# Self attention from split halves by 32-row matmuls, with one pool of six PSUM banks

## The diff under test

In self attention the stacking matmuls and their copies go. Maxima (`mo`) and scores (`so`) are made from the split halves where they lie: head j of a group is on 32 rows, and its products are three matmuls of 32 rows each, summed in PSUM; the four heads go to four PSUM banks, one after the other. The maximum is transposed for all four heads at once (`to`), kept in a tile of its own and subtracted by a fourth matmul of two rows. Cross attention keeps the stacked form. The pool has six banks, the two of the scores among them, and the feed-forward part takes two of these as its own. The string of the order is new throughout, and so is the choice between VectorE and GpSimd for the low parts (GpSimd has 13 of 16 context chunks where it had 7). The scratch tile of rope shares memory with a slice of the modulated input.

```diff
-WORK_BANKS, Y_BANKS = 4, (2, 3)
+WORK_BANKS, Y_BANKS, U_BANKS = 6, (2, 3), (4, 5)
 HS = 4
 LAG = 2
 CONSTS, ACT_CONSTS = 9, 9
 MOD_PHASES = (0, 1, 2, 3, 5)
 RB_ROWS = (2, 3, 4, 5)
-SEL = {("K", "lo"): 0, ("K", "hi"): 2, ("Q", "hi"): 3, ("Q", "lo"): 4}
+SEL = {"hi": 0, "lo": 1}
+OWN, CROSS = (0, 3), (1, 4)
...
+                self.u_held[e[1]] = [last.get(b) for b in U_BANKS]
             if e[0] == "dn" and e[2] == 0:
-                in_ffn = True
                 self.banks[e] = list(Y_BANKS)
-            elif e[0] in ("x", "ctx", "f", "fc", "k", "t", "v", "vc", "gate", "m") or (e[0] == "y" and e[2] == 0):
-                wide = 2 if e[0] in ("v", "y") else 1
-                self.banks[e] = [b for b in oldest if not (in_ffn and b in Y_BANKS)][:wide]
+            elif e[0] in ("x", "ctx", "f", "fc", "k", "t", "v", "vc", "gate", "m", "s", "mo", "to", "so") or (e[0] == "y" and e[2] == 0):
+                wide = 2 if e[0] in ("v", "y") else HG if e[0] in ("mo", "so") else 1
+                self.banks[e] = [b for b in oldest if not (in_ffn and b in Y_BANKS + U_BANKS)][:wide]
...
-        selector = sb("selector", [P, HG * 7 * HD], F32R)
+        selector = sb("selector", [P, HG * 4 * HD], F32R)
+        minus = sb("minus", [P, TP], F32R)
...
-        fa, fs = sb("fa", [P, 2, N]), sb("fs", [P, N])
+        fa, fs = sb("fa", [P, 2, N]), xm[:, 0, :]
...
-        kst = last_stack[:, 0:2 * HG * N].rearrange("p (a h n) -> p a h n", a=2, h=HG)
         qst = sb("qst", [P, 2, HG, N], F32R)
+        halves = qst.rearrange("p a h n -> p (a h n)").rearrange("p (u b n) -> p u b n", u=4, b=2)
+        shift = sb("shift", [P, 2, N], F32R)
 
...
-        ps_s = psum("ps_s", [P, 2, 512])
         ps_o_all = psum("ps_o", [P, 2, 512])
         ps_o, ps_sum = ps_o_all[:, 0, 0:N], ps_o_all[:, 1, 0:N]
-        ps_u = [ps_s[:, 0, 0:N], ps_s[:, 1, 0:N], ps_o, ps_sum]
+        ps_u = [wk[:, U_BANKS[0], 0:N], wk[:, U_BANKS[1], 0:N], ps_o, ps_sum]
...
+        def split_heads(e):
+
+            own = halves[:, kept(*e[1:4])] if e[1] in OWN else src[:, unit(e)]
+            return own[:, 0, :], own[:, 1, :]
+
+        def kept(p, g, kd):
+
+            return (2 * g + (kd == "Q")) % 4
+
...
+                elif kind == "mo":
+
+                    _, p, g = e
+                    pe.wait_ge(s.f_lo, at("f_lo", ("h", p, g, "Q")))
+                    keys, queries = halves[:, kept(p, g, "K")], halves[:, kept(p, g, "Q")]
+                    to = [bank(e, j) for j in range(HG)]
+                    for q in range(TT):
+                        for n_, (a, b) in enumerate(((0, 0), (0, 1), (1, 0))):
+                            for j in range(HG):
+                                rows = slice(HD * j, HD * (j + 1))
+                                mm = pe.matmul(to[j][0:TP, q * N:(q + 1) * N], queries[rows, a, q * TP:(q + 1) * TP], keys[rows, b, :],
+                                               start=(n_ == 0), stop=(n_ == 2))
+                                if q == TT - 1 and n_ == 2:
+                                    mm.then_inc(s.own_max_full, 1)
+                elif kind == "to":
+
+                    _, p, g = e
+                    pe.wait_ge(s.own_m_ready, at("own_m_ready", ("mo", p, g)))
+                    to = bank(e)
+                    for q in range(TT):
+                        mm = pe.matmul(to[:, q * TP:(q + 1) * TP], own_mhl[:, q].rearrange("p h n -> p (h n)"), ident_bf[0:TP, 0:TP], start=True, stop=True)
+                    mm.then_inc(s.own_shift_full, 1)
+                elif kind == "so":
+
+                    _, p, g = e
+                    if nth[e] == 0:
+                        pe.wait_ge(s.act_const, 5)
+                    pe.wait_ge(s.own_shift_free, at("own_shift_free", ("to", p, g)))
+                    keys, queries, down = halves[:, kept(p, g, "K")], halves[:, kept(p, g, "Q")], shift[:, g % 2]
+                    to = [bank(e, j) for j in range(HG)]
+                    for k in range(TT):
+                        for n_, (a, b) in enumerate(((0, 0), (1, 0), (0, 1))):
+                            for j in range(HG):
+                                rows = slice(HD * j, HD * (j + 1))
+                                pe.matmul(to[j][0:TP, k * N:(k + 1) * N], keys[rows, a, k * TP:(k + 1) * TP], queries[rows, b, :], start=(n_ == 0), stop=False)
+                        for j in range(HG):
+                            rows = slice(HD * j, HD * j + 2)
+                            mm = pe.matmul(to[j][0:TP, k * N:(k + 1) * N], minus[rows, :], down[rows, :], start=False, stop=True)
+                            if k == TT - 1:
+                                mm.then_inc(s.own_s_full, 1)
...
-                    two = ago(e, 2)
-                    if two:
-                        pe.wait_ge(s.s_free, at("s_free", two))
+                    to = bank(e)
                     for k in range(2):
                         kt = 2 * c + k
-                        mm = pe.matmul(ps_s[0:kp, b, k * N:(k + 1) * N], keys[0:STACKM, g % (3 if cross else 2), j, kt * kp:(kt + 1) * kp], qst[0:STACKM, g % 2, j, :],
+                        mm = pe.matmul(to[0:CP, k * N:(k + 1) * N], kstc[0:STACKM, g % 3, j, kt * CP:(kt + 1) * CP], qst[0:STACKM, g % 2, j, :],
                                        start=True, stop=True)
                     mm.then_inc(s.s_full, 1)
...
+                elif kind == "mo":
+                    _, p, g = e
+                    for j in range(HG):
+                        dve.wait_ge(s.own_max_full, at("own_max_full", e, j))
+                        dve.tensor_reduce(mx[:, j, :], wk[0:TP, plan.banks[e][j], 0:2 * N].rearrange("p (a n) -> p a n", a=2), AX.X, ALU.max).then_inc(s.own_max_free, 1)
+                    dve.wait_ge(s.own_max_free, at("own_max_free", e))
+                    last = ago(e, 1)
+                    if last:
+                        dve.wait_ge(s.own_shift_full, at("own_shift_full", ("to",) + last[1:]))
+                    tops = mx[:].rearrange("p h q -> p q h")
+                    dve.tensor_copy(own_mhl[:, :, :, 0], tops).then_inc(s.own_m_top, 1)
+                    dve.wait_ge(s.own_m_top, at("own_m_top", e))
+                    dve.tensor_tensor(own_mhl[:, :, :, 1], tops, own_mhl[:, :, :, 0], ALU.subtract).then_inc(s.own_m_ready, 1)
...
+                    if e[1] in OWN and e[2] >= 2:
+                        act.wait_ge(s.own_s_full, at("own_s_full", ("so", e[1], e[2] - 2)))
+                    elif e[1] in CROSS and e[2] >= 2:
+                        act.wait_ge(s.k_full, at("k_full", ("k", e[1], e[2] - 2, "Q", 1)))
+                    act.activation(split_heads(e)[0], fa[:, unit(e), :], ACT.Copy).then_inc(s.f_hi, 1)
...
+                elif kind == "to":
+                    _, p, g = e
+                    act.wait_ge(s.own_shift_full, at("own_shift_full", e))
+                    act.activation(shift[:, g % 2, :], wk[:, plan.banks[e][0], 0:N], ACT.Copy).then_inc(s.own_shift_free, 1)
...
+                elif kind == "so":
+                    _, p, g = e
+                    earlier = ago(("a", p, g, 0), 2)
+                    if earlier:
+                        act.wait_ge(s.av_done, at("av_done", earlier))
+                    for j in range(HG):
+                        act.wait_ge(s.own_s_full, at("own_s_full", e, j))
+                        act.activation(probs(p, g, 0)[:, j, :, :], wk[0:TP, plan.banks[e][j], 0:2 * N].rearrange("p (a n) -> p a n", a=2),
+                                       ACT.Exp, scale=SCALE).then_inc(s.own_s_free, 1)
```

More of the change, by code:

```diff
@@ L156, in events_by_kind @@
         vc=[(layer, i) for layer in layers for i in range(CT)], ln=tiles, nrm=tiles, x=tiles, rb=[(p,) for p in RB_ROWS], f=projections, h=projections,
-        k=[e + (i,) for e in projections for i in range(2)], v=[(p,) for p in own],
-        m=[(p, g, u) for p, g in groups for u in range(4 * HG if p in cross else HG)], t=[(p, g, half) for p, g in groups for half in range(2)],
-        s=[e + (j,) for e in ctx_tiles for j in range(HG)], a=ctx_tiles,
+        k=[(p, g, "Q", i) for p, g in groups if p in cross for i in range(2)], v=[(p,) for p in own],
+        mo=[e for e in groups if e[0] in own], to=[e for e in groups if e[0] in own], so=[e for e in groups if e[0] in own],
+        m=[(p, g, u) for p, g in groups if p in cross for u in range(4 * HG)], t=[(p, g, half) for p, g in groups if p in cross for half in range(2)],
+        s=[e + (j,) for e in ctx_tiles if e[0] in cross for j in range(HG)], a=ctx_tiles,
         o=groups, d=groups,
@@ L246, in __init__ @@
         self.m_ready = new("m_ready")
+        self.own_max_full = new("own_max_full")
+        self.own_max_free = new("own_max_free")
+        self.own_m_top = new("own_m_top")
+        self.own_m_ready = new("own_m_ready")
+        self.own_shift_full = new("own_shift_full")
+        self.own_shift_free = new("own_shift_free")
+        self.own_s_full = new("own_s_full")
+        self.own_s_free = new("own_s_free")
```

(64 more changed lines are left out.)

58 lines of the change are left out of this document (26 added, 32 removed).

## What the kernel has to compute

```python
# layer 0; layer 1 is the same without rope, with other modulation, biases and gates
q, k, v = jnp.split(_adaln(x, cond, ln1_w, ln1_b) @ qkv_w.T, 3, axis=-1)
q, k = _rope(heads(q)), _rope(heads(k))                    # heads: (224, 16, 32)
w = jax.nn.softmax(jnp.einsum('bqhd,bkhd->bhqk', q, k) * 32 ** -0.5, axis=-1)
x = x + jnp.einsum('bhqk,bkhd->bqhd', w, heads(v)).reshape(B, L, 512) @ sa_out_w.T
x = x + cross_attention(_adaln(x, cond, ln2_w, ln2_b), ctx) @ ca_out_w.T   # 750 keys, the same form
h = jax.nn.gelu(_adaln(x, cond, ln3_w, ln3_b) @ ffn_w1.T + ffn_b1, approximate=False)
x = x + (h @ ffn_w2.T + ffn_b2)                            # 2048 hidden
```

## Baseline

| what | us |
|---|---|
| time, median of 3 runs (467.6 to 469.47) | 469.12 |
| profiled execution, span of the slowest core | 465.7 |
| spans of the eight cores | 458.9 to 465.7 |
| TensorE busy, matmuls | 418.4 (90%) |
| VectorE busy | 343.6 (74%) |
| ScalarE busy | 266.8 (57%) |
| GpSimd busy | 128.1 (28%) |

### One profiled run, no edit

The page is one execution under the profiler, slowest core; times in us unless marked ns, Lnnn a source line. Parts: engine busy times, 40 slices in busy tenths (PEclk is TensorE's granted clock), DMA queues, the critical chain, the costliest instruction groups (busy, mean ns, idle before and its releaser), DMA issues.

```text
span 465.7 us, 9126 instructions; the slowest of 8 cores (458.9 to 465.7 us)
## 1 busy us (share of the span) xinstructions
PE 418.4 (90%) x3248; PEld 341.4 (73%) x3248; DVE 343.6 (74%) x758; ACT 266.8 (57%) x544; POOL 128.1 (28%) x138
## 2 busy tenths in 40 slices
PE   2989778988589999989999999999999999969995
PEld 1868677865378776569988788887887775659884
DVE  0787988998698888698764677787778895444555
ACT  8434533595246656547565586874567565336661
POOL 2341512022422010132235530015252000345661
PEclk9999957999775999899999999999999998959999
DMA  8778569475743241035887966625532700025761
GB/s 189 208 203 233 150 172 246 108 194 141 167 133 118 48 99 24 2 86 129 219 230 209 213 195 183 177 75 161 141 114 67 202 11 1 4 66 116 200 180 39
DMA packets 32902, 63.47 MB, mean 136 GB/s; under 512 B 4205, under 2 KB 4205, under 8 KB 32859
## 3 DMA queue, kind: packets, MB, share of 16 engines
q1 hardware_dynamic: 32859, 62.90, 51.7%
HBM read 54.74 MB, written 3.53 MB: 125 GB/s over the span
## 4 chain that ended last, share of the span: by engine, by line
PE 58%; DVE 18%; DMA 8%; ACT 5%; issue 4%; POOL 3%; SPq 2%; DVEq 0%; ACTq 0%
PE wk L66 7%; PE wk L68 7%; PE wk L67 7%; PE ps_s L797 6%; PE ps_o L817 5%; PE wk L767 5%; PE ps_o L820 5%; DMA sb_raw<-main 4%; DMA sb_craw<-ctxw 4%; PE wk L702 3%; DVE sb_raw L870 2%; PE ps_s L66 2%; PE ps_s L67 2%; PE ps_s L68 2%; DVE sb_xm L1017 2%
## 5 line engine op out<-in xcount | busy, mean ns | idle before, releaser
L1221 POOL TENSOR_TENSOR sb_w_lo_parts<-sb_raw,sb_w_hi_parts 128x512 fp32r<-128x512 f32 x63 | 83.6, 1339 | 148.1 <-ACT sb_w_hi_parts L1081 148.0
L1081 ACT ACTIVATE sb_w_hi_parts<-sb_raw 128x512 fp32r<-128x512 f32 x112 | 67.6, 628 | 35.6 <-DMA sb_raw<-main 30.3
L1165 ACT ACTIVATE sb_pt<-ps_s 125x448 f32<-125x448 f32 (+1 forms) x128 | 63.6, 542 | 39.4 <-PE ps_s L797 37.7
L996 DVE TENSOR_REDUCE sb_mx<-wk 112x1 f32<-112x376 f32 x128 | 61.5, 542 | 9.6 <-PE wk L767 9.2
L797 PE MATMUL ps_s<-sb_qst,sb_kstc 98*125 98x224 f32 (+1 forms) x256 | 47.3, 296 | 4.0 <-ACT sb_pt L1165 3.2
L797 PEld LDWEIGHTS ps_s<-sb_qst,sb_kstc 98*125 98x125 f32 (+1 forms) x256 | 36.6, 190 | 15.9 <-issue 6.2
L875 DVE TENSOR_TENSOR sb_w_lo_parts<-sb_raw,sb_w_hi_parts 128x512 fp32r<-128x512 f32 x49 | 36.7, 760 | 7.5 <-ACT sb_w_hi_parts L1081 6.7
L1039 DVE TENSOR_TENSOR sb_qst<-sb_xm,sb_qst 128x224 fp32r<-128x224 f32 x32 | 19.5, 610 | 30.3 <-ACT sb_qst L1186 30.3
L870 DVE CUSTOM_DVE_ANT_0 sb_raw<-sb_raw,sb_cond_row 128x512 f32<-128x512 f32 x48 | 36.4, 789 | 4.5 <-DMA sb_raw<-main 4.5
L767 PE MATMUL wk<-sb_kstc,sb_qst 96*112 96x376 f32 x128 | 37.7, 380 | 2.2 <-DVE sb_mx L996 0.7
L820 PE MATMUL ps_o<-sb_pt,sb_ones 125*32 125x224 f32 (+1 forms) x512 | 37.6, 366 | 0.0
(11 more groups left out here) (144 smaller groups left out, 1078.8 us busy)
## 6 DMA issues: line engine op xcount, KB each, us to landing
sb_raw<-main SPq DMA_DIRECT2D x160, 256.0 KB, 4.0
sb_kstc<-sb_srck SPq DMA_DIRECT2D x48, 93.8 KB, 3.3
sb_kstc<-kflat SPq DMA_DIRECT2D x12, 375.0 KB, 6.5
sb_craw<-ctxw SPq DMA_DIRECT2D x16, 256.0 KB, 3.6
kflat<-sb_srck SPq DMA_DIRECT2D x4, 750.0 KB, 5.6
sb_row_bias<-rows SPq DMA_DIRECT2D x4, 224.0 KB, 5.5
sb_ctx_raw<-ctx SPq DMA_DIRECT2D x1, 672.0 KB, 9.4
sb_ctx_raw<-ctx SPq DMA_DIRECT2D x1, 448.0 KB, 7.3
```

The source lines that it names most:

```text
L996: dve.tensor_reduce(mx2[:, u // 4, u // 2 % 2, u % 2:u % 2 + 1], wk[0:TP, b, 0:HALF], AX.X, ALU.max).then_inc(s.max_free, 1)
L1081: act.activation(split_chunk(c)[0], raw[:, i % RAW, :], ACT.Copy).then_inc(s.w_hi, 1)
L1165: act.activation(probs(p, g, c)[:, j, :, :], ps_s[0:kp, nth[e] % 2, 0:2 * N].rearrange("p (a n) -> p a n", a=2), ACT.Exp, scale=SCALE).the ...
L1221: pool.tensor_tensor(lo, raw[:, i % RAW, :], f32(hi), ALU.subtract).then_inc(s.w_lo_pool, 1)
```

## Forecast, written ahead of the run

TensorE was taken to bound self attention, with VectorE sharing the limit in the first layer. Cheaper matmuls save 1.1 us per group, 9 us in all; 60 per cent, 6 us, reaches the end: 463 us, range 452 to 478.

## Measured

Change in run time: +4.0%.

The changed kernel takes 488.47 us (median of 4 runs, 486.84 to 490.04) against 469.3 us of the kernel before beside it: 1.0403 times, with a 95% interval of 1.0356 to 1.0451. It is 19 us slower, not 6 us faster. In some executions the cores of one die show a lower granted clock than the others and take some per cent longer; the ratios leave these executions out, the medians do not.

The account below looks back on a forecast made before the run.

Parts of the forecast that it names:

- The bound: Both self-attention stretches: TensorE busy 41.79 of 49 us and 39.24 of 40 us sets the limit, shared with VectorE in the first.
- The overlap: Self-attention maxima and scores: 32-row tiles overlap at 0.05 us a matmul, so a group saves 1.1 us, the kernel 9 us.
- The strongest way to be slower: Self attention: row tiles do not overlap, 0.11 us each, 18 us more in all, kernel 480 us; slower overall given 0.25.
- 60 per cent of the saved matmul time reaches the end: Self attention: of 9 us TensorE time saved, 60 per cent, counted as 6 us, shortens the kernel.
- nothing either way for the new order in cross attention: Cross attention: the new order of events was counted as neither gain nor loss.
- The pooled banks: PSUM pool of six banks: counted as nothing either way.

## Review

### Why the prediction was wrong

The prediction said 463 us, 6 us faster: TensorE sets the pace of self attention, its matmuls get 9 us cheaper, 60 per cent of that reaches the end (5.4 us, written as 6), and the new order and the pooled banks cost cross attention nothing. Measured were 488.5 us against 469.3 us.

**The bound was right in the second layer and, on the slowest core, wrong in the first.** The prediction took TensorE as the limit of self attention in both layers, shared with VectorE in the first. In the second layer TensorE was busy 57.8 of 59.2 us, and in the chain of waits of that part the matmul lines shown add up to 82.5 per cent. In the first layer the largest line of the chain on the slowest core, from 64 to 113 us, was a transfer of weights with 15.0 per cent, and no line of matmuls had more than 5.0 per cent; on core 2 the matmul lines shown add up to 56.8 per cent.

**The overlap was right, and undersized.** The prediction read the pace of matmuls on 32 columns, 0.05 us each, as tiles that overlap, and gave 32-row tiles that pace: 2.9 us per group of four heads against 4.0 us. Measured are 24 maxima matmuls in 0.80 us and 32 score matmuls in 1.02 us, 0.03 us each, so 1.9 us per group and, by this count, about 17 us less matmul time in eight groups rather than 9 us. TensorE's busy time over the whole span fell by 7.7 us on core 2 (412.9 to 405.2 us); late starts at the borders of the bursts, by about 0.1 us each, and a lower clock took back part of the rest. The strongest way to be slower that it named, row tiles that do not overlap, did not happen. The Trainium skill says in "TensorEngine Tiling (Array Packing)", Key Properties, that different tiles can load weights and multiply in parallel; this trace agrees, with starts 0.03 us apart of matmuls that are each under way for 0.3 us.

**The step that failed: that 60 per cent of the saved matmul time reaches the end.** None of it did. The two parts with self attention became 3.8 and 4.0 us longer. In the second layer TensorE's busy time fell from 57.8 to 54.2 us (core 2) while its idle time rose from 1.4 to 8.0 us, so it no longer sets the pace there; in the chain of waits the matmul lines shown fell from 82.5 to 33.5 per cent, and the largest line is VectorE's reduction of the maxima, with 9.7 per cent. (About 2.8 us of the busy time are products of the context that the new order moved into this part.) Two runs show that cheaper work does not help. With the maxima made in one pass instead of three, 2.2 us of matmul work per layer less by the 0.034 us of each matmul, the part took 64.0 us against 63.8 us at the same clock. With the reductions over 16 keys instead of 224 it stayed at 63.8 us. Only leaving the maxima out altogether, with their bursts, transposes, copies and banks, brought it from 63.2 to 57.6 us. This points to the hand-overs and the banks rather than the work of the chain, though no run changed these alone: each burst asks for four of six banks at once, and maxima, VectorE, transpose, ScalarE and scores follow each other per group, where the stacked form passed its work on in smaller pieces. The waits name both: 3.0 us for banks and 1.2 us for the hand-over in the second layer's part. Ahead of the eight maxima bursts of the whole span TensorE waited 10.4 us, 8.3 us of it for banks. The Trainium skill says on the same page, under PSUM Pressure, that different row tiles write to different PSUM banks; this kernel is built that way, and no run here puts two of them in one bank. Under PSUM Bottleneck it says that tiling speeds up TensorE but not the evacuation of PSUM. The trace agrees: a group's matmuls went from 4.0 to 1.9 us, while an exponential that empties a bank still takes 0.54 us and a reduction of maxima 0.62 us.

**The second step that failed: nothing either way for the new order in cross attention.** The same operations took 91.5 and 85.4 us there instead of 86.5 and 80.8 us, about half of the 19 us. With the old order put back between the layer norms of cross attention alone, and all else as changed, the ratio to the kernel before went from 1.040 to 1.020, and the second layer's cross attention from 85.4 to 80.5 us; the first layer's came back only in part, to 89.8 us. The pooled banks, also counted as nothing, are not at fault in the old order: there cross attention took 86.5 and 79.2 us with the pool and 86.6 and 80.5 us without. Nor is the choice of engine for the low parts of weights, context, inputs and outputs: with the old one put back the ratio was 1.040.

**A term that the prediction did not have: the granted clock.** TensorE's mean granted clock over the span was 0.94 to 0.96 on the eight cores before and is 0.92 to 0.93 now. In the second layer's cross attention the old order has 1.00 on most cores and 80.8 us. The new order has 0.98 and 85.4 us; where one core kept 1.00 in it, in the run with short reductions, it took 83.8 us. So of the 4.6 us there 3.0 are the order's own waits, and 1.6 come with the fall of the clock. In the first layer, from 55 us to the end of self attention, the clock of core 2 went from 0.89 to 0.79; TensorE's busy time fell by only 2.9 us there, while its idle time rose from 10.2 to 17.7 us. On core 2 the falls in the second layer's cross attention come right after stretches in which TensorE waited, and with the old order put back there all eight cores kept 1.00.

**The main cause, then.** The change made TensorE's work cheaper in parts where TensorE was not the limit, or then stopped being it, and paid with a new form and a new order of events that make TensorE wait: over the whole span of core 2 it is busy 7.7 us less and idle 25.9 us more (47.2 to 73.1 us). Cross attention became 9.6 us longer and self attention 7.8 us. These are linked: with the whole old order and the old choice of engine under the new form, cross attention is as quick as before, self attention loses 12 and 9 us, and the kernel takes 488.2 us, the same total. With the old form in the new order of self attention, and the new choice of engine, it takes 529.2 us. Neither order carries both parts.

**What stays open.** How the loss in self attention divides between the banks held by bursts, the hand-overs from engine to engine and the lower clock was not separated, nor whether an order exists in which the new form gains; a seventh bank for the bursts was not tried. Nor was it found which single exchange of events costs the waits in cross attention, nor why the first layer's cross attention came back only in part.

### What to carry to other kernels

Before pricing work that is taken off the busiest engine, ask what that engine will wait for once it is cheaper, and count the stage's next chain (banks held, hand-overs) and not a share of the saving. Check in the chain of waits of each stage that the engine is the limit there, as a busy share alone does not tell. Operations that burst over most of the PSUM banks trade matmul time for waits, so count who holds each bank at the time of the burst. When a change comes with a new order of the whole program, price the parts that it does not otherwise touch: here an untouched part lost 4.6 us in the second layer, and won all of it back with its old order alone. And compare the granted clock part by part, because a part can grow by more than its waits.

### What the runs showed of the hardware

Matmuls of 32 rows in four row groups, each group with a bank of its own, started every 0.034 us (24 in 0.80 us), where stacking matmuls with the same 224 columns and 128 rows started every 0.10 us or so: three times the pace, though one such matmul is still under way for about 0.3 us. The last multiplication of two rows joined the same rhythm, four in 0.11 us. At the border between 32-row and 128-row matmuls the first start is late by 0.1 us: 0.21 us from one to the next (287.29 to 287.50), where 0.11 us is the pace.

The same 753 matmuls of cross attention in the same order took 83.8 us at a granted clock of 1.00, 85.4 us at 0.98 and 86.4 to 86.8 us at 0.96. Between the first two TensorE's busy time differs by 1.6 us (77.25 and 78.8 us).
